# A sparse attention and expert block: the pace of GpSimd's indirect transfers, 29 steps instead of 32

## The diff under test

The turn of the transfer `op` (0 to 51) of batch b was step `9 + op * 32 // 52` of batch b + 1; it becomes step `9 + op * 29 // 52`. The first turn stays at step 9; the last, that of `op` 51, goes from step 40 to step 37 (steps 8 and 5 of batch b + 2). The paced batches are 0 to 13; the last two have turns of their own.

```diff
             def pace(b, op):
 
                 if op % EVERY == 0:
-                    wait_alone(pool, "pool", l2_done, b * BSTEPS + (BSTEPS + GATHER_AT + op * BSTEPS // ROW))
+                    wait_alone(pool, "pool", l2_done, b * BSTEPS + (BSTEPS + GATHER_AT + op * PACE_STEPS // ROW))
...
             EVERY = 1
+            PACE_STEPS = BSTEPS - 3
             ROW = HALVES * TOPK + 2
```

## What the kernel has to compute

```python
pair = relu(h[:, :, None, :] - h[:, None, :, :] + b1)      # 256 x 256 pairs, 128 wide
pair = relu(einsum('bijf,gf->bijg', pair, W2) + b2)
sim  = einsum('bijg,og->bijo', pair, W3)[..., 0] + b3[0]   # diagonal set to 0
_, top_idx = top_k(sim, 25)
scores = einsum('bhid,bhjd->bhij', q, k) / sqrt(2)         # 32 heads of 2, only at top_idx
ao = softmax(scores) @ v
...
x = x + attention(layernorm(x)) + experts_and_shared(layernorm(x))
```

## The kernel as it stood

| what | value |
|---|---|
| median of three runs | 1821.03 us |
| the profiled execution: its time, its span | 1814.31 us, 1812.6 us |
| busy over the span: TensorE, VectorE, ScalarE, GpSimd | 91%, 83%, 80%, 61% |
| busy in the 106 us from 690 to 796 us (about 1.3 batches of the paced stretch): TensorE, VectorE, ScalarE, GpSimd | 96.90, 93.01, 93.88, 73.44 us |
| the gathers, line 725: number, busy, mean of one, idle time before them | 800, 887.3 us, 1109 ns, 498.3 us |

### One profiled run, no edit

How to read it: one execution, slowest core, us unless ns; L and a number is a source line. 1 busy time by engine, 2 the same in 40 slices (tenths; PEclk the granted TensorE clock), 3 DMA queues, 4 the chain that set the end, 5 groups by cost and what they waited for, 6 DMA issues and landing times.

```text
span 1812.6 us, 30715 instructions
## 1 busy us (share of the span) xinstructions
PE 1641.6 (91%) x9092; PEld 746.2 (41%) x9092; DVE 1496.8 (83%) x4205; ACT 1441.3 (80%) x2787; POOL 1102.5 (61%) x1009
## 2 busy tenths in 40 slices
PE   7994799999999999899999999899998999998998
PEld 6731222222222222222222222222222599997887
DVE  6882578989989898888988998989897588866777
ACT  5693899989998999989998999999898787743342
POOL 3207066767676777767666777767676634355555
PEclk9997899999999999999999999999998999999999
DMA  5623011111111111111111111111221266532333
GB/s 188 250 73 115 12 43 48 46 45 47 43 49 44 47 47 43 49 44 49 41 49 44 47 48 43 49 44 47 68 63 37 62 202 187 173 123 85 108 111 105
DMA packets 80073, 136.87 MB, mean 76 GB/s; under 512 B 22336, under 2 KB 46528, under 8 KB 79936
## 3 DMA queue, kind: packets, MB, share of 16 engines
q0 software_dynamic: 31744, 69.27, 13.6%
q1 hardware_dynamic: 48192, 65.91, 11.0%
HBM read 95.24 MB, written 39.85 MB: 75 GB/s over the span
## 4 chain that ended last, share of the span: by engine, by line
ACT 44%; PE 35%; issue 8%; another core or an unknown queue 5%; DVE 2%; DMA 1%; SPq 0%; ACTq 0%; DVEq 0%
ACT arena L1077 24%; ACT arena L1125 17%; PE ps L929 14%; PE ps L891 14%; PE ps L903 5%; DVE hTs_low L1678 1%; PE ps L946 1%; DMA arena<-slot_inputs 1%; ACT arena L1129 0%; DVE arena L1702 0%; DVE arena L1696 0%; ACT hTe_high L1202 0%; ACT ps L1112 0%; ACT arena L1188 0%
## 5 line engine op out<-in xcount | busy, mean ns | idle before, releaser
L725 POOL DMA_INDIRECT arena<-kv_rows,gidx x800 | 887.3, 1109 | 498.3 <-issue 222.5
L891 PE MATMUL ps<-arena,w2t 128*64 128x512 f32 x4096 | 969.5, 600 | 89.6 <-ACT arena L1125 50.3
L1125 ACT ACTIVATE arena<-ps,b 128x1024 f32<-128x1024 f32 x512 | 627.4, 1227 | 151.2 <-remote 99.8
L891 PEld LDWEIGHTS ps<-arena,w2t 128*64 128x64 f32 x4096 | 293.2, 137 | 759.3 <-issue 703.3
L1322 DVE TENSOR_SCALAR arena<-arena 128x256 f32<-128x256 f32 x1184 | 370.8, 370 | 97.9 <-remote 64.9
L1322 DVE TENSOR_SCALAR arena<-h_now 128x256 f32<-128x256 f32 x1184 | 370.6, 369 | 80.0 <-remote 40.0
L1077 ACT ACTIVATE arena<-ps,h_now 128x256 f32<-128x256 f32 x864 | 376.8, 618 | 0.0
L1077 ACT ACTIVATE arena<-ps,arena 128x256 f32<-128x256 f32 x756 | 326.2, 604 | 0.0
L903 PE MATMUL ps<-arena,w3win 128*32 128x512 f32 x2048 | 248.0, 602 | 39.1 <-ACT arena L1125 34.6
L903 PEld LDWEIGHTS ps<-arena,w3win 128*32 128x32 f32 x2048 | 53.6, 109 | 223.0 <-issue 117.9
L1496 DVE TENSOR_TENSOR arena<-arena 128x1152 f32<-128x1152 f32 (+4 forms) x160 | 100.3, 627 | 0.3
(11 more groups left out here) (157 smaller groups left out, 2096.6 us busy)
## 6 DMA issues: line engine op xcount, KB each, us to landing
arena<-kv_rows,gidx POOLq DMA_INDIRECT x800
slot_inputs<-arena SPq DMA_DIRECT2D x16, 640.0 KB, 3.9
arena<-slot_inputs SPq DMA_DIRECT2D x40, 256.0 KB
slot_outputs<-arena SPq DMA_DIRECT2D x40, 256.0 KB
arena<-in_L_attn_x_dram SPq DMA_DIRECT2D x16, 256.0 KB, 2.9
xn_rows<-arena SPq DMA_DIRECT2D x16, 256.0 KB, 3.8
arena<-in_L_attn_x_dram SPq DMA_DIRECT2D x8, 512.0 KB
arena<-xn_rows SPq DMA_DIRECT2D x8, 512.0 KB
```

Source lines behind the costliest of these rows:

```text
L725: pool.indirect_dma_start(out=kvg[:, h, r, :], out_offset=None, in_=kv_dram, in_offset=bass.IndirectOffsetOnAxis(ap=gidx[:, h, r:r + 1], a ...
L891: last = nc.tensor.matmul(ps_l2(n)[v * G2:(v + 1) * G2, u, :], w2t[:, :], r1[:, n % R1, 4 * u + 2 * v:4 * u + 2 * v + 2, :], start=True, s ...
L1125: nc.scalar.activation(r2[:, n % R2, :].rearrange("p (u n) -> p u n", u=2), ps_l2(n), ACT.Relu, bias=b2[:, 0:1]).then_inc(r2_done, 1)
```

## Forecast, written ahead of the run

The prediction took TensorE, VectorE and ScalarE together to bound the paced stretch. It counted half of the at most 4.5 us that could come back: 1821 - 2 = 1819 us, range 1811 to 1828 us.

## Timing with the edit

The edit cost 2.7% of the run time.

The changed kernel takes 1868.4 us, the median of ten runs (1855.12 to 1879.95), beside 1820.03 us for the kernel before (ten runs, 1814.32 to 1828.36). The ratio is 1.0267, with a 95% interval of 1.023 to 1.0303: the change makes the kernel slower by about 48 us. The profiled executions differ by 57.7 us of span (1870.3 against 1812.6 us; the one of the kernel before was the fastest of its ten, so this is more than the 48 us of the medians), and it is those 57.7 us that the traces have to explain.

A forecast was written before the change was run, and what follows sets the result against it.

The forecast's parts named there:

- TensorE, VectorE and ScalarE bound the kernel together: In the paced stretch, these three are busy 96.9, 93.0 and 93.9 us of the table's 106 us.
- The last transfers go out earlier, the next batch starts on its indices, and GpSimd's idle time gathers ahead of them: At batch ends, last transfers may go three steps, 7.7 us, earlier; the next half starts about 4 us sooner.
- At most 4.5 us in 1000 us can come back, where VectorE waits for rows: At VectorE's line 1466 product: 1.2 us lost on transfers and 3.3 us with no releaser named; half was counted.
- GpSimd can set the time only by delivering rows late or by getting in another engine's way: In the paced stretch, GpSimd is busy 73.4 of 106 us and computes nothing, so only these two ways remain.
- The strongest slower way: VectorE pays 0.5 us in more meetings, 1842 us: Closer transfers meet VectorE's wide instructions: 0.5 us in three more meetings in each of 14 batches, 21 us later.

## Afterwards

### Why the prediction was wrong

The prediction said 1819 us, with a range of 1811 to 1828 us and a chance of 0.08 that the kernel would be slower by over 0.5%. It took 1868.4 us.

The main cause of the 48 us: while GpSimd issues one transfer behind another, the steps that TensorE has finished are seen late by VectorE and ScalarE, and GpSimd's turns, as they make it stop, decide how long that lasts. The change moved the stops. In 1000 us of the paced stretch there are now 23 runs of 14 or more transfers without a stop, where there were 13 (the longest has 24 transfers, where it had 26), and VectorE and ScalarE stand idle behind them: VectorE's waits for TensorE's count grew from 90.1 to 142.6 us and ScalarE's from 93.1 to 132.9 us. At one place that could be compared transfer by transfer, GpSimd stopped three transfers (3.8 us) later than before, two steps that TensorE had finished at 429.1 and 430.8 us were counted at 435.9 and 436.0 us, and ScalarE's wait went from 1.36 to 4.13 us. Fourteen batch intervals together took 1195.4 instead of 1145.2 us, 50.2 of the 57.7 us between the two traces.

Of the steps of the prediction:

- *TensorE, VectorE and ScalarE bound the kernel together.* Right: an idle time of VectorE and ScalarE that nothing hides came out as time.
- *The last transfers go out earlier, the next batch starts on its indices, and GpSimd's idle time gathers ahead of them.* Right: the first transfer of a batch begins 1.2 us behind the write of its indices instead of 4.7 us, and the idle time ahead of it is 4.43 us.
- *At most 4.5 us in 1000 us can come back, where VectorE waits for rows.* Right, and it came back in full: that idle time went from 4.5 to 0.0 us. It is about a tenth of what was lost elsewhere.
- *GpSimd can set the time only by delivering rows late or by getting in another engine's way.* The sentence holds, but this is the step that failed: the second half of it was looked for in one form alone, transfers that meet VectorE's wide instructions. The form that mattered was in the waits of the kernel before, 50.0 us of ScalarE and 49.0 us of VectorE with no releaser named, at the lines that need TensorE's count. Following the long ones back to what GpSimd had just done would have shown it: of ScalarE's nine waits of over 2.5 us there, eight end 1.0 to 2.3 us after GpSimd's last transfer of a run.
- *The strongest slower way: VectorE pays 0.5 us in more meetings, 1842 us.* Not this: VectorE's busy time was 1494.5 us against 1496.8, the transfers lasted 1112 ns against 1109, and the 24 products that use the rows took 1.80 to 1.82 us each between 300 and 1300 us.

That GpSimd's issuing comes first and the late count follows is shown by taking the turns out altogether, so that GpSimd itself never waits for the count: 2188.02 us (one run), where steps finished during the eighth or a later transfer of a run were counted over 2 us late in 84 of 110 cases and steps finished while GpSimd stood still in 0 of 82. In one of its runs three steps that TensorE had done by 621.08 us were not acted on before 632.98. That the closer spacing is not needed for a loss is shown by a run with the old spacing of 32 steps and all turns three steps earlier: 1862.64 us, 1.0161 times the time before (1.0082 to 1.0239), with waits for the count of 144.5 us (VectorE) and 129.6 us (ScalarE) in 1000 us, about as long as with the change. How much the spacing adds is not settled. With six pauses a batch put in that landing rows set and not TensorE, VectorE's waits for the count fell from 142.6 to 15.7 us in 1000 us, but ScalarE's did not fall and the kernel took 1885.0 us, as GpSimd then delivered its rows late and VectorE waited 146.9 us for them; that shows little, as VectorE was then itself the late engine.

That the change lost its time in this way is read from the two traces. No run that moved or added stops confirmed it by its time: with the turn of three transfers set back to the old stop the kernel took 1877.6 us, with the old turns for the first 27 transfers 1924.37, with the new spacing begun two steps later 1945.22, with six or three pauses a batch 1885.0 and 1900.39, where the theory of the late count had said at most 1870 us. Two of these times (1877.6 and 1885.0) lie where they were expected if that theory is wrong or single stops matter little. Each of these edits also moved what the transfers met on VectorE, so none tests the stops alone.

The clock has a part in the loss. Before, TensorE was granted full speed from 200 to 1300 us without a break; after, it had 58.0 us at half clock there. At the place compared above the clock fell at 435.2 us, when TensorE had been idle for 1.49 us and had done a single matmul since. Over the whole span the time at half clock grew by 65.5 us, which costs at most 32.7 us of the 57.7. That is not to be added to the waits, as slower matmuls are in part what VectorE and ScalarE wait for. The Trainium skill describes in "TensorE: Matmul & The Clock Gate", section "HAM oscillation — how this bites in real kernels", a kernel whose TensorE pauses again and again for its operands, drops to half clock after the pauses and pays for it each time anew. The trace agrees in the drops, 14 of them between 200 and 1300 us, and in their price: behind one such pause eleven matmuls, the first of them at half clock, took 4.21 us, where 24 take 5.37 us at full clock in the kernel without turns. Here, though, TensorE paused in the middle of a step, where the program has no wait for operands.

What stays open: why TensorE's count comes late while GpSimd issues. The trace shows that it is the count more than the work, as steps that take 1.9 us each are announced two or three within 0.35 us, though TensorE too stands idle in the middle of steps at such times. It doesn't show which part of the chip holds the increments back, nor whether it is GpSimd's issuing or the moving of the rows behind it, nor why, in the kernel with six pauses, ScalarE waited 2.1 us behind one run of 11 transfers and 4.8 us behind another. It also isn't shown that the order before is the best there is: six others, earlier, later, partly old or with pauses, were slower by 1.6 to 5.8%, and several of them have a second thing in their traces, transfers that last 3 to 9 us beside unbroken rows of VectorE and make GpSimd late. The prediction's own question, what such a change is worth with GpSimd's stops left where they were, was not answered by any run.

### What to carry to other kernels

A schedule that reads like a deadline ("this transfer not before step n") can be the brake that keeps a side engine from running without a stop; before moving it in either direction, see which waits of the main engines end just after the side engine stops. An idle engine is not free to use: here GpSimd stood still for some 30% of the paced stretch, and some of those stops were what let the others go on. Where TensorE's granted clock stands at full speed all through the main stretch, a change that lengthens its pauses can cost that as well, as the 14 drops here did, so the clock belongs in the estimate of a loss.

### What the runs showed of the hardware

- TensorE's finished steps can stay unseen while GpSimd issues indirect transfers back to back. In the longest case that the text shows, three steps done at 621.08 us were seen at 632.98 us. During such a time TensorE itself also issues single matmuls 1.4 us apart, in the middle of a step where the program has no wait for it. The kernel before has one run like this:

```profile
1355.41 3.41 PE L891 MATMUL ps<-arena,w2t 128*64 128x512 f32 x11
1359.64 0.59 PE L891 MATMUL ps<-arena,w2t 128*64 128x512 f32 x1 [0.83 <-issue]
1361.06 1.00 PE L891 MATMUL ps<-arena,w2t 128*64 128x512 f32 x1 [0.83 <-issue]
1362.47 1.01 PE L891 MATMUL ps<-arena,w2t 128*64 128x512 f32 x1 [0.41 <-issue]
```

  These are rows of TensorE's timeline before. The first single matmul takes 0.59 us at full clock and the next ones 1.0 us: the clock falls to half at 1361 us, for 10.2 us, the only time between 200 and 1600 us in that trace.
- What led to that run is the other surprise, an indirect transfer beside unbroken rows of VectorE. GpSimd's timeline before:

```profile
1334.69 7.60 POOL L725 DMA_INDIRECT arena<-kv_rows,gidx  x1 [0.30 <-issue]
1342.60 1.69 POOL L725 DMA_INDIRECT arena<-kv_rows,gidx  x1 [0.30 <-issue]
```

  and VectorE's beside it:

```profile
1335.07 1.42 DVE L1322 TENSOR_SCALAR arena<-arena 128x256 f32<-128x256 f32 x5
1336.38 5.35 DVE L1322 TENSOR_SCALAR arena<-h_now 128x256 f32<-128x256 f32 x20
1341.64 1.83 DVE L1486 TENSOR_TENSOR arena<-arena 128x1600 f32<-128x1600 f32 x1
```

  The transfer ends at 1342.29, 0.6 us behind the last of these 25 rows, after 7.60 us instead of the usual 0.95. Of the 63 transfers of over 3 us between 300 and 1300 us in all nine traces each lay beside 8 to 28 rows of VectorE, which was busy for at least 87% of it. The Trainium skill has in "SBUF — State Buffer", section "Who interferes with whom", that VectorE in its two-port mode and GpSimd exclude each other from a shared pair of ports, and that the one that comes second is fully blocked and not merely slowed. The trace agrees as far as GpSimd goes: it lost 6.6 us, while VectorE's last 20 rows took 5.35 us, 0.27 us each. Which mode the rows ran in, and why the transfer did not get in between two of them, no run here shows.
